# The key root of layer two: from a power on GpSimd to a square root on ScalarE and a reciprocal on VectorE, in new orders of all engines

**Trace summary.** One profiled execution on the slowest core, in us unless ns is written; L12 is line 12 of the kernel. 1 busy time (PEld: TensorE's weight loads), 2 busy tenths in 40 slices (PEclk: granted clock), 3 DMA queues, 4 the chain that ended last, 5 costly groups with the idle time before them and its releaser, 6 DMA issues.

```text
span 2045.5 us, 46039 instructions
## 1 busy us (share of the span) xinstructions
PE 1523.8 (74%) x15344; PEld 1146.5 (56%) x15344; DVE 1123.0 (55%) x2910; ACT 877.0 (43%) x1789; POOL 940.2 (46%) x1246
## 2 busy tenths in 40 slices
PE   3755857787788887887878777797977877788840
PEld 2433545554466666676666656565764666566630
DVE  5565556657555655556465656566555555524332
ACT  2441433353355454553544444453643545355520
POOL 3335062534425154425336455546646456625555
PEclk8777988899899999998999988898998989899975
DMA  6986641413334425353344535364463644546643
GB/s 151 238 212 170 152 112 22 112 45 93 99 87 130 111 90 124 110 125 101 102 105 136 116 122 132 117 144 123 134 150 105 140 127 110 162 125 187 190 141 93
DMA packets 467085, 258.04 MB, mean 126 GB/s; under 512 B 231537, under 2 KB 454321, under 8 KB 466865
## 3 DMA queue, kind: packets, MB, share of 16 engines
q1 hardware_dynamic: 399696, 178.00, 33.8%
q0 software_dynamic: 22784, 54.55, 9.6%
q10 hardware_dynamic: 44384, 22.55, 3.9%
HBM read 127.28 MB, written 127.40 MB: 125 GB/s over the span
## 4 chain that ended last, share of the span: by engine, by line
PE 38%; issue 15%; DVE 14%; POOL 10%; another core or an unknown queue 6%; DMA 5%; SPq 3%; ACT 3%; DVEq 0%; ACTq 0%; POOLq 0%
PE s3r L1636 11%; POOL rt L817 4%; PE s2m L1636 4%; POOL yard L933 2%; PE s3r L1939 2%; PE s1b L1706 2%; PE s3r L1963 2%; SPq L652 2%; DVE th L1486 2%; DMA yard<-y_d,slot 2%; PE s2r L1814 2%; DVE mx L1285 2%; POOL h3l L913 2%; DVE m L1366 1%
## 5 line engine op out<-in xcount | busy, mean ns | idle before, releaser
L913 POOL TENSOR_TENSOR h3l<-th,h3h 96x256 f16<-96x256 f32 (+2 forms) x288 | 199.2, 693 | 602.7 <-ACT h3h L1140 600.1
L1486 DVE SCALAR_TENSOR_TENSOR th<-th,s3r 96x256 f32<-96x256 f32 (+2 forms) x288 | 119.4, 415 | 288.1 <-ACT th L1135 259.8
L933 POOL DMA_INDIRECT yard<-y_d,slot x192 | 192.6, 1003 | 85.8 <-issue 39.9
L1140 ACT CAST h3h<-th 96x256 f16<-96x256 f32 (+2 forms) x288 | 116.5, 405 | 247.8 <-DVE th L1492 124.0
L889 POOL DMA_INDIRECT rows_d<-rows,slot x192 | 188.1, 980 | 67.7 <-issue 66.8
L1366 DVE TENSOR_REDUCE m<-s2r 128x3 f32<-128x384 f32 x256 | 135.4, 553 | 151.2 <-remote 99.3
L1636 PE MATMUL s3r<-yard,xg 128*128 128x128 f16 x1920 | 183.1, 227 | 46.8 <-DVE th L1492 20.6
L1127 ACT COPY yard<-s3r 128x1024 f16<-128x1024 f16 x160 | 162.2, 1014 | 63.1 <-remote 36.4
L1636 PE MATMUL s3r<-yard,xu 128*128 128x128 f16 x1920 | 181.1, 225 | 3.0 <-issue 2.9
L1636 PEld LDWEIGHTS s3r<-yard,xg 128*128 x1920 | 133.0, 101 | 77.4 <-issue 63.6
L1135 ACT ACTIVATE th<-s3r 96x256 f32<-96x256 f32 (+2 forms) x192 | 72.8, 379 | 217.7 <-PE s3r L1636 179.8
(11 more groups left out here) (326 smaller groups left out, 3705.0 us busy)
## 6 DMA issues: line engine op xcount, KB each, us to landing
yard<-rows_d SPq DMA_DIRECT2D x160, 256.0 KB
y_d<-yard SPq DMA_DIRECT2D x160, 256.0 KB
rows_d<-share ACTq DMA_DIRECT2D x21, 1024.0 KB, 6.8
part_d<-part SPq DMA_DIRECT2D x32, 512.0 KB, 3.6
stacks<-part_d SPq DMA_DIRECT2D x192, 64.0 KB
land<-part_d SPq DMA_DIRECT2D x96, 64.0 KB
part<-part_d SPq DMA_DIRECT2D x96, 64.0 KB
x<-in_L_attn_x SPq DMA_DIRECT2D x16, 256.0 KB, 2.6
```

The lines of the kernel that those rows point to most:

```text
L913: g.tensor_tensor(h3l[0:m, n % 2, :], th3[0:m, n % 2, :], h3h[0:m, n % 2, :], ALU.subtract).then_inc(sem("low3"), 1)
L933: g.indirect_dma_start(got4[:, n % RING4, :], None, y_d[k][:, :], bass.IndirectOffsetOnAxis(ap=slot4[:, b, t, j:j + 1], axis=0)).then_inc( ...
L1140: s.copy(h3h[0:m, n % 2, :], th3[0:m, n % 2, :]).then_inc(sem("high3"), 1)
L1486: v.scalar_tensor_tensor(h, h, 1.0, bk[0:m, 0:2 * P], ALU.add, ALU.mult).then_inc(sem("gate3"), 1)
```

**Timings so far.**

- median of 3 runs: 2054.55 us (2050.47 to 2056.04)
- profiled execution: 2047.37 us, span 2045.5 us
- TensorE matmul busy: 1523.8 us, 74%
- VectorE busy: 1123.0 us, 55%
- GpSimd busy: 940.2 us, 46%
- ScalarE busy: 877.0 us, 43%
- mean granted clock of TensorE: 0.887 of full speed

**Reference program.**

```python
# layer two, attention; x is the normalised input, H=16 heads of HD=16, L=64
xh = x.reshape(Bx, Sx, H, HD).transpose(0, 2, 1, 3)
c = einsum('bhsd,hld->bhsl', xh, Wdkv)
mu, var = c.mean(-1, keepdims=True), c.var(-1, keepdims=True)
c = (c - mu) * rsqrt(var + 1e-05)          # the key root: one number for each token and head
c = c * ln_g + ln_b
scores = einsum('bhsl,bhtl->bhst', q_lat, c) / sqrt(L)   # causal softmax, values, two projections
# layer two, experts: top 6 of 32 by sigmoid(x @ gate_w)
act = silu(einsum('td,edf->tef', x, wg)) * einsum('td,edf->tef', x, wu)
routed = einsum('tef,efd,te->td', act, wd, combine)
```

**Modification.** GpSimd's power goes. VectorE's last scaling by 1/L moves into the scale of ScalarE's square root; VectorE then takes the reciprocal, and TensorE's transposes wait for the second of its two events. All five orders are new; their first lines are shown.

```diff
     "sp": (
-        "51111111115555555515555055551005555201111111110281030048111111111121082801008211131111111028800301111811111121"
...
+        "11111511115555555515555055550100555521111111110128000311118111111421028810020811111111132018803001811111121110"
...
     "act": (
-        "75555675567653733353533357335335111151171115115115171150115150173503330733333333727223227727333770011111071131"
...
+        "75555675676375333535335337353535711115111151551117115101151013513307530373333333772772222372111112113311003170"
...
-            gp.wait_ge(*event("var2_made", it, 1))
-            g.tensor_tensor(rt2[:, :, :], rt2[:, :, :], less_half[:, :].unsqueeze(2).to_broadcast([P, T, H]), ALU.pow).then_inc(sem("root2"), 1)
-            yield
...
             s.copy(x2h, two(bk)).then_inc(sem("x2_parts"), 1)
             yield
+            act.wait_ge(*event("var2_made", it, 1))
+            s.activation(rt2[:, :, :], rt2[:, :, :], ACT.Sqrt, scale=1.0 / L).then_inc(sem("root2"), 1)
+            yield
             act.wait_ge(*fullm(it, "logit"))
...
             v.tensor_reduce(rt2[:, :, :], pr2[:, :, :].rearrange("p t (h d) -> p t h d", d=HD), AX.X, ALU.add).then_inc(sem("var2_summed"), 1)
             dve.wait_ge(*event("var2_summed", it, 1))
-            v.tensor_scalar(rt2[:, :, :], rt2[:, :, :], 0.0, L * EPS, ALU.max, ALU.add).then_inc(sem("var2_scaled"), 1)
-            dve.wait_ge(*event("var2_scaled", it, 1))
-            v.tensor_scalar(rt2[:, :, :], rt2[:, :, :], 1.0 / L, None, ALU.mult).then_inc(sem("var2_made"), 1)
+            v.tensor_scalar(rt2[:, :, :], rt2[:, :, :], 0.0, L * EPS, ALU.max, ALU.add).then_inc(sem("var2_made"), 1)
             yield
             dve.wait_ge(*event("root2", it, 1))
+            v.reciprocal(rt2[:, :, :], rt2[:, :, :]).then_inc(sem("rs2_made"), 1)
+            dve.wait_ge(*event("rs2_made", it, 1))
             dve.wait_ge(*event("row_low", it, 1))
             v.tensor_copy(rw2, rt2[:, :, :].unsqueeze(3).to_broadcast([P, T, H, HD])).then_inc(sem("rs2_made"), 1)
             yield
...
-            pe.wait_ge(*event("rs2_made", it, 1))
+            pe.wait_ge(*event("rs2_made", it, 2))
             pe.wait_ge(*freem(it, "rs"))
```

More of the change, by code:

```diff
@@ L47 @@
     "sp": (
-        "51111111115555555515555055551005555201111111110281030048111111111121082801008211131111111028800301111811111121"
-        "02881302001181111111208810008331333111111111233333333333323333108833333033003333111111183311133233333313323308"
-        "83331333320803303311111111133333321388333331338032333303300111111133113333323883333333108333333033331300333211"
-        "11111113333333321348804333333103038230311331111111333233318833344033138333200033111311111133323334883133433380"
@@ L52 @@
-        "31333203300111111113314334338283333333183033334343333313003323301111133111143333438323813330333810330433203311"
-        "11111113343333288133333333833313432433333323388333343343333338333333333333333333333333333343343333333333333343"
-        "34333333333333334334333333333333834343334444401234678"
+        "11111511115555555515555055550100555521111111110128000311118111111421028810020811111111132018803001811111121110"
+        "12880001811131112111082180003381333111111211331333333333323333018833333333300330331331113318213111313333330333"
@@ new lines @@
+        "23333188333300330331333113111281331113333032331883330300133383111112113131333333238383103338330333003313113111"
+        "11331123333334433308233180030333333313311181121133113343343330333321338844033003313311111118332113333334413208"
+        "83333330001333111831111211334334333323883013833333300033331333311111112113343334333333301328338433400330333333"
+        "81331111111121333314433338233833132338343334333333333333332833833333333383333333333333333343343333333333334334"
+        "33333333333333843343333333333333343433334444401234678"
@@ L55 @@
     ),
     "gp": (
[L57 to L60, removed]
@@ L61 @@
-        "34400434433443443443444433443433323232344443277337773343340043444344433333232324444323443477373737343443444333"
-        "33343444324234244334434443773327733734333333333444344344434443433344344344434434443433344344344434434443433344"
-        "344344434434443433343444444444444444444444444444444444444440012345677"
+        "55555335535533553355550555533333332320072337773333333232002773777334322333332333007777733333323320032777773333"
+        "33323320037777732333333322333332333333003337733773733333333333233230033333233377377337333333332233300333327733"
@@ new lines @@
+        "77733333333223332377377337333003334344344344334434334343232344443333003277337737334443444334343433334344243243"
+        "43343004332444434773377373344443434433434443244234344344433230047733773733444344433333242333323773333777330034"
+        "34434443444343434333332432444343444333443300234443773773373443444343344434434343324244344434437723773337333444"
+        "24234333343333333773377373323334443444344434443333443444344434443443334344344434443443443334434434443443444343"
+        "33433444444444444444444444444444444444444440012345677"
@@ L64 @@
     ),
     "act": (
-        "75555675567653733353533357335335111151171115115115171150115150173503330733333333727223227727333770011111071131"
-        "13011170113133113731113313337888888888888788888888271118112121811132121111200331130111013033333338883288388888"
-        "38882238882882888328111338113100111013113011103111131313333333888888888828881118811828281188118212113112138311"
-        "38110011033300333233322388838828882888388288888888333838000111101111101111111111118883383383338338833883338333"
@@ L70 @@
[L70 to L79, removed]
@@ L80 @@
-        "11331331338838883833883338833383882333888828288832332333323833383333333333333333333333333333333333333333333388"
-        "33888888333333333333333333883333333833333883333333333333333333333338833333333833333333333333338833333333883333"
-        "333383333333333333333333333338333333338333333333333330011234788"
+        "75555675676375333535335337353535711115111151551117115101151013513307530373333333772772222372111112113311003170"
+        "11101173033113117117333333337888888888288871118811888212881178112283121171128100113130131003323338888822383883"
@@ new lines @@
+        "88283882332883828888838333811100110113113013110113111111133333888388383288888882882888882823281111121133811003"
+        "10113113010111111333338883388388838823888888288288832282338230001111111011101111111111133883383338833888338833"
+        "83333233833833323332883332382332888833323833333333833333833333300333311313331313110113133033110311331313111313"
+        "33133333333333333333883383233388333383883388223833882233388288833388323383300333383338333111311330131311331301"
+        "11101331131133313133333333333333333328883388838832882338388223888288338823383333383381113001133113011101131131"
@@ new lines @@
+        "33311031111333333333333388833883832883388338388232338833828838823822833383333333331113111113311113111333330031"
+        "10111018883333303338338338388338833838833333388333838833383338283333323233332332328332833330033031110110331133"
+        "31131311311311133113133133333333333333338883333882338333388333388338288233388283338832332888233008333111381313"
+        "31130111011331101333113113313133333333333333333883888323838838823382388388282883328882311133181311811313313100"
+        "31131033333031131013131333333333333388833883383882388338388223338833828823883283328333383333333333311131111111"
@@ new lines @@
+        "11111001881803333303333033113183313833383388338833383338833333388333323383388332323338383323283323333823331183"
+        "33300311301331101311303331311113133131311331333333333338883883383388338833838832338831181311883228831183311322"
+        "83112113328113333113311311333333333323322333883338383838338838833383883333883338388338283382333233833238333333"
+        "33333333333333333333333333333333388833338833338388333388333333333333333833383833338833338388333333333333333388"
+        "3333833333333833333338333333333333333333333333333333333333333333333330011234788"
@@ L83 @@
     ),
     "dve": (
[L85 to L98, removed]
+        "16165555116111355113111311551131131553553555501000550330551533331111111121121131121121100210021272732230077073"
@@ new lines @@
+        "18838388888888188118887831311113113111111111112283220020028272812237030107787883888888888888878231132212311231"
+        "21121131811321121173281138130000700377088733881888888888818811871311311113111311211221328112002100287283223700"
+        "37077881888888888818811881873311311131311312282312111211200820038727322110777008888888818888888878111133133131"
+        "33232223832112237321123281131113111831313003003033733887707388038138888838831881113838171831131113123322323230"
+        "02008321732113232311081131831373077733088183888833181188388188388187311131312122112311211283121730023002138138"
@@ new lines @@
```

(39 more changed lines are left out.)

**After the run.** Run time went down by 3.3%.

The kernel after takes 1986.14 us, the median of four runs (1980.95 to 1997.16), beside 2055.3 us for the kernel before in the same comparison. The ratio is 0.9673, 95% interval 0.9628 to 0.9718: 69 us less. The profiled execution took 1987.0 us, its span 1984.8 us.

The account below looks back on a forecast made before the run. Bound by VectorE's wait for GpSimd's power: 4.7 plus 0.18 us an image become at most 2.05, saving 45 us in all; less 10 us for the load behind the root leaves about 35, so 2019 us, range 1988 to 2050.

Parts of the forecast that it names:

- this wait: VectorE's copy that spreads the root waits for GpSimd's power: 75.5 us over 16 images, 4.7 us each.
- the new orders: All five engines' step lists: they move everything else too, no row prices them, and they widen the range.
- the price of the replacement: Table load, ScalarE's root and VectorE's reciprocal: at most 1.28 + 0.22 + 0.55 = 2.05 us an image.
- the old wait and multiplication: Per image, VectorE's exposed 4.7 us wait and the 0.18 us multiplication ahead of the power go away.
- the load behind the root: Second ScalarE table load per image, 16 x 1.28 = 20 us on an engine 43% busy; half charged, 10 us.
- The prediction's rival: ScalarE reaches the root late, VectorE still waits 4.7 us, both loads delay the pages' tanhs: about 2075 us; slower: 0.09.
- GpSimd's freed time: GpSimd gets 87 us (16 x 5.42) back for the low halves that TensorE waits for; counted as nothing.

**Why the prediction was right in its cause and short in its size.**

**The main cause.** The gain comes from ending a stall of 5.4 us in each of 16 images, in which VectorE's next listed step, a copy, waited for GpSimd's power of 128x32 numbers and every page step listed behind it waited too. Shortening that one instruction to 0.24 us by a product, with the orders, engines and waits of the kernel before, took the kernel to 1960.0 us from 2045.9. The square root and reciprocal in the orders of the kernel before took 1986.0 us; the full change took 1986.1 us beside 2055.3. The prediction named this wait and its length, 4.7 us an image, and that held: VectorE waited 75.5 us before and 6.7 us after. Its size did not: a gain of about 35 us was forecast and 69 us came, which puts the median of 1986.1 us 2 us below the range of 1988 to 2050. That it came so near to the range was in part luck: the range was widened for the new orders, which turned out to be worth some 10 us, while the gain that was missing came from elsewhere in the sum.

**The step that failed: the price of the replacement.** The prediction charged every image with at most a table load, a root and a reciprocal, fully exposed, 1.28 + 0.22 + 0.55 = 2.05 us, or 33 us in all. Measured, VectorE waited 6.7 us in all 16 images together for the root, and the reciprocal took 0.35 us instead of 0.55: with 16 x 0.35 = 5.6 us that is 12 us, not 33. With the 78 us (16 x 4.88) of the old wait and multiplication gone, and the 10 us charged for the load behind the root left out as well, the sum gives 66 of the 69 us measured. Two things hid the rest of the charge. In 13 of 16 images VectorE had other steps listed between the variance and the reciprocal, and it waited for the root in only 8. And ScalarE can load the table ahead of the wait for the variance, as these rows of ScalarE in one image of the kernel after show (start, length, line):

```profile
576.98 1.28 ACT L1064 ACT_TABLE_LOAD   x1
579.12 0.23 ACT L1064 ACTIVATE rt<-rt 128x32 f32<-128x32 f32 x1 [0.86 <-DVE rt L1334]
579.37 1.28 ACT L1135 ACT_TABLE_LOAD   x1
580.66 0.38 ACT L1135 ACTIVATE th<-s3r 96x256 f32<-96x256 f32 x1
```

The load had ended 0.86 us before the root could start, and VectorE waited 0.29 us in this image. In 3 of 16 images the load had ended before the variance was there; in the other 13 the root began 0.01 us behind the end of its load, so there the list of VectorE did the hiding, or the wait stayed.

**The load behind the root.** The prediction charged 10 us for it. With an exponential in place of the square root in the kernel after, so that no load stands ahead of it or behind it, the kernel took 1991.2 us at a ratio of 0.9692, beside 0.9673 with them. The charge was 0 within the intervals. The prediction's rival, that VectorE still waits 4.7 us an image and both loads stand on the path of the pages' tanhs, for 2075 us, did not come about: VectorE waited 0.4 us an image.

**What the sum left out: the clock behind the stall.** While VectorE waited, TensorE had work for 2.8 of 5.5 us on average, and its granted clock fell behind the stall: on average over 16 images 0.675 and 0.748 in the two stretches of 4 us from 5.5 to 13.5 us behind the start of the power, against 1.00 and 0.971 at the same distance from the square root. The 15344 matmuls took 1523.8 us before and 1497.9 us after. The transposes of the spread root, which wait for the copy and so come soon behind the stall, show it; their group by line, first in the kernel before:

```profile
L1793 PE MATMUL s2m<-ident,xn 128*128 128x128 f32 x64 | 14.3, 364 | 19.9 <-DVE xn L1340 15.1 <-ACT pr L1074 4.8
```

and in the kernel after:

```profile
L1793 PE MATMUL s2m<-ident,xn 128*128 128x128 f32 x64 | 10.0, 278 | 2.7 <-ACT pr L1074 2.7
```

364 ns a matmul became 278; with the power replaced by a product in the orders before it was 275. The Trainium skill, "Advanced Engine Details and Errata", section "Clock Domains", says that the array's clock is gated to 1.2 GHz when it is idle. The stretches here agree on the lower level, one half of full speed, with shares between 0.5 and 1 where the level changes within a stretch; it came behind the idle time, in one image with 1.00 in the 5.5 us of the stall and 0.57 in the 8 us behind them. Not all of the better clock is owed to the end of the stall: with the power put back in the new orders the mean over ten runs was 0.894, beside 0.886 in the kernel before and 0.904 in the kernel after, and behind the stall the two stretches had 0.84 and 0.80. How much of the 69 us is this clock alone was not isolated: the 26 us of TensorE time are not all on the path that ends last. With the product alone VectorE's wait fell by 74 us and the time by 86, but those 12 us more are no larger than the interval of that ratio.

**The new orders.** The prediction gave them no price. With the power put back on GpSimd, they took 2032.7 us at a ratio of 0.9949, so they are worth 0.5%, about 10 us. VectorE also waited less for ScalarE's root in them, 6.7 us instead of 21.2 us with the same root in the orders of the kernel before.

**GpSimd's freed time.** The prediction counted the 87 us that GpSimd gets back as nothing, and that was right: with a power of the same length put behind the product, which nobody waits for, the kernel took 1965.2 us beside 1960.0 without it, inside the intervals.

**What stays open.** The product, which leaves out the root, was 26 us faster than the square root and reciprocal in the same orders. VectorE waited 20 us less for it (1.1 beside 21.2 us), was spared the 5.6 us of the reciprocals and kept 2.9 us of the multiplication, which is 23 us; no run took these apart.

**What to carry to other kernels.**

In a list of steps with a fixed order, price a slow instruction by what stands idle while the next listed step waits for it, not by its engine's share of busy time: 87 us of power cost 5 us, inside the intervals, when nobody waited for it, while shortening the power that VectorE waited for gave 86 us. A replacement that takes more total work on another engine can be nearly free if the engine that waits has other steps listed meanwhile, or if part of the work, like a table load, can start before the data arrive; look at the order before charging it in full. When a stall empties TensorE, look also at the granted clock of the microseconds behind it and at the mean duration of the first matmuls there.

**What the runs showed of the hardware that was not expected.**

- The power of 128x32 numbers on GpSimd took 5.42 us, while a product of the same operands on the same engine took 0.239 us: 23 times as long.
- The 32 table loads of 1.283 us each, 41 us of ScalarE, made no measurable difference in the new orders; behind the 16 that follow a root the next activation began 0.01 us after the load's end.
- A stall of 5.5 us was followed by some 8 us in which the granted clock was 0.675 to 0.748 on average in the orders before, and 0.80 to 0.84 in the new orders, where TensorE was busy 3.8 instead of 2.8 us of the stall. The clock's loss thus lay behind the wait, where no wait is listed.
